# First attention of a decoder: scores from packed fp32r high and low parts, two heads per matmul operand

## The chip, the cores and the metric

The program runs on one core of one Trainium2 chip. The metric is the device time of one execution in microseconds (us), from the first to the last instruction of that core with the little that lies around them. TensorE is written PE, its weight load PEld, VectorE DVE, ScalarE ACT, GpSimd POOL, and SyncE SP; SP issues nearly all DMAs. In the views of the trace, L531 is line 531 of the kernel file.

## What is computed

The reference is a two-layer post-norm decoder over 8 sequences of 128 tokens with 512 features. Each sub-layer is added to its input and normalized. Only the first of the six sub-layers is touched:

```
x = layernorm(x + attn0(x, w_q, w_k, w_v, w_o))     # the change is in here
x = layernorm(x + linear_attention(x, ctx, ctx))
x = layernorm(x + lora_ffn(x))
x = layernorm(x + state_space(x))                   # by far the longest part
x = layernorm(x + attention1(x, ctx, ctx))
x = layernorm(x + routed_ffn(x))

def attn0(x, w_q, w_k, w_v, w_o):                   # 32 heads of 16 features
    q, k, v = (heads(x @ w.T) for w in (w_q, w_k, w_v))
    scores = einsum('bhqd,bhkd->bhqk', q, k) / sqrt(16)
    return concat(softmax(scores) @ v) @ w_o.T
```

All of it is fp32. Where the kernel uses the faster fp32r matmul it splits each operand in a high part (rounded to fp32r) and a low part (the rest), and adds the three products high·high, high·low and low·high.

## The kernel before

`decoder` calls one function per sub-layer, one after the other. `attention0` takes the batch in four pairs of sequences. For each pair it runs three steps.

**Project.** PE turns the pair's x (`enter`), then makes k, q and v with `split_products` (three fp32r matmuls per product). k and q come out transposed, 512 features in four tiles of 128 rows, 256 token columns; each takes 48 matmuls of 256 columns, v takes 24 of 512. ACT copies k to `kT` (L367) and q to `qz` (L373), where the upper and the lower 64 rows go to two copies that are zero elsewhere. DVE multiplies `kT` by four masks (L432) and so makes `km`: in `km[:, j]` only the 16 rows of head j (of four) in each half are left.

**Attend.** There are 16 units per pair (`NU`), each of four heads of one sequence. A unit is one fp32 score matmul of 512 columns (L531: `qz` against the four masked copies of `km`), the maximum and the subtraction on DVE (L455, L457), the exponential on ACT (L390), four transposes on PE (L491), a copy on ACT (L387), and four small matmuls with v of 17 columns (L547). PE works in the order score of unit i, transposes of unit i-2, product with v of unit i-3. Two PSUM banks hold scores (`ring_s`), two hold projections and transposes (`ring_a`). Every fourth unit DVE divides by the sums (`divide`, L442 and L443). In the last pair DVE also takes six statistics of earlier rows (`gather`, L194) between the units.

**Output.** After the attend step PE makes the next pair's projections, then transposes the attention output and multiplies by w_o (24 matmuls of 512 columns); DVE adds the result to `res`.

PE, ACT and DVE run the pairs in a hardware loop of three turns, the last pair is written out. SP only loads x and the weights. At the start the four weights arrive one by one, ACT rounds them and DVE makes their low parts (L414). The order of work is the program's order on each engine; semaphores hold the rest together.

Of the kernel before, what the change touches and what calls it, by code (L numbers as in the profile page):

```python
# [4 lines left out]
F32 = mybir.dt.float32  # L5
F32R = mybir.dt.float32r
# [7 lines left out]
P = 128  # L14
B = 8
D = 512
# [6 lines left out]
DK0 = D // H0  # L23

# [248 lines left out]
def attention0(nc, c, t, res, norm, x, w_attn, later):  # L273
# [4 lines left out]

    with ExitStack() as s:
# [3 lines left out]
        def sem(name):  # L283
            return c.enter_context(nc.semaphore("a_" + name))
# [6 lines left out]
        raw = [sb(f"raw{i}", [P, KT, D]) for i in range(len(ORDER))]  # L291
# [7 lines left out]
        shifted, probs, probsT = sb("shifted", [P, 2, D]), sb("probs", [P, 2, D]), sb("probsT", [P, 2, D])  # L299
        peak = sb("peak", [P, 2, 4])  # L300
        rden = sb("rden", [P, H0 // 2])
        attn = sb("attn", [P, 2, D])
# [5 lines left out]
        x_hi, attn_hi, km_ready = sem("x_hi"), sem("attn_hi"), sem("km")  # L308
# [16 lines left out]
        with nc.Block() as block:  # L325

            @block.sync
            def _(sp):
                sp.dma_start(xin[:, :, :], x[0:2, :, :].rearrange("b t d -> t b d")).then_inc(x_in, 16)
                for i, name in enumerate(ORDER):  # L330
                    sp.dma_start(raw[i][:, :, :], w_attn["qkvo".index(name)].rearrange("(k p) n -> p k n", p=P))\
                        .then_inc(w_in[i], 16)
                sp.dma_start(res[:, :, :], x.rearrange("b t d -> t b d")).then_inc(res_in, 16)

                def load(n):
                    sp.dma_start(xin[:, :, :], x[at(n * 2, 2), :, :].rearrange("b t d -> t b d")).then_inc(x_in, 16)

                ring_s.wait_taken(sp, None, ("x", 1))
                load(1)
                with sp.Fori(0, PAIRS - 2) as it:  # L340
                    ring_s.wait_taken(sp, it, ("x", 1))
                    load(it + 2)
                later.issue(sp)
                sp.wait_ge(res_in, 16)

            @block.gpsimd
            def _(pool):
                nc.gpsimd.memset(qz[:, :, :, :], 0.0).then_inc(set_up, 1)
                nc.gpsimd.memset(va[:, :, :, DK0:], 1.0).then_inc(set_up, 1)

            @block.scalar
            def _(act):
# [10 lines left out]
                def project(it, n):  # L363

                    for half in range(2):
                        bank = ring_a.to_read(act, it, ("k", half))
                        nc.scalar.activation(kT[:, 2 * half:2 * half + 2, :].rearrange("p k n -> p (k n)"),  # L367
                                             bank[:, :], ACT.Copy).then_inc(ring_a.freed, 1)
                    for half in range(2):
                        bank = ring_a.to_read(act, it, ("q", half))  # L370
                        for r in range(2):
                            rows = slice(64 * r, 64 * r + 64)
                            ins = nc.scalar.activation(  # L373
                                qz[rows, r, 2 * half:2 * half + 2, :].rearrange("p k n -> p (k n)"), bank[rows, :], ACT.Copy)
                        ins.then_inc(ring_a.freed, 1)
# [25 lines left out]
                act.wait_ge(set_up, 2)  # L401
# [4 lines left out]
            def _(dve):  # L406
# [21 lines left out]
                def project(it, n):  # L428

                    ring_a.wait_taken(dve, it, ("k", 1))  # L430
# [56 lines left out]
            def _(pe):  # L487
# [34 lines left out]
                def attend(it, enter_next, project_next):  # L522
                    pe.wait_ge(km_ready, nth(it, 4, 3))

                    pe.wait_ge(ring_a.freed, nth(it, NU + 6, 5, 2))
                    for i in range(NU + 3):
                        if i < NU:
                            j, u = divmod(i, 8)
                            e, r = divmod(u, 2)
                            bank = ring_s.to_fill(pe, it, i)  # L530
# [8 lines left out]
                        if i >= 3:  # L539
# [4 lines left out]
                            ring_a.wait_taken(pe, it, n)  # L544
                            for h in range(4):
                                c0 = (4 * (u % 4) + h) * (DK0 + 1)
                                ins = nc.tensor.matmul(bank_o[:, c0:c0 + DK0 + 1],  # L547
                                                       probsT[:, n % 2, h * P:(h + 1) * P], va[:, j, 4 * u + h],
# [15 lines left out]
                run(pe, enter, project, attend)  # L564

# [1710 lines left out]
```

## Time and profile before

| | |
|---|---|
| time, median of 3 runs | 2389.23 us (2387.58 to 2390.7) |
| span of the profiled execution | 2387.9 us |
| PE busy in it | 2246.0 us, 94% |
| DVE, ACT, POOL busy | 69%, 48%, 31% |
| first attention, from the start | about 268 us |
| one of its pairs | about 61.7 us |

The profiled execution is 1.3 us under the median, so it stands for the timed runs. The page gives shares over the whole span; the first attention is its first ninth, and it has to be read by stretches, unit by unit. PE is written as busy whenever a matmul of it is in flight, also where a short matmul waits for its weight load. The start times of two matmuls that follow each other tell more than their durations, since matmuls overlap.

### The profile page before, as it was taken

The page shows a single profiled execution, that of the slowest core. Times are in us where ns is not written, and L with a number is a line of the kernel's source. Part 1 is how long each engine was busy: PE and PEld are TensorE (multiplying, and loading weights), DVE is VectorE, ACT ScalarE, POOL GpSimd, SP SyncE. Part 2 cuts the span into 40 slices and gives each one's busy share as a digit, 9 for nine tenths or more (in the row PEclk, how much of TensorE's full clock was granted, in tenths as well). Part 3 has the DMA queues.
Part 4 walks back from the last instruction along what each step waited for, and adds up shares of the span by engine and source line. Part 5 has one row for each costly group of instructions (what it writes and reads, how often), then busy time and mean ns, then how long its engine had stood idle before and what let it go on. Part 6 is the DMA issues. An engine that isn't in the chain of part 4 may idle for free. (4 is left out here: it accounts for less than half of the span.)

```text
span 2387.9 us, 40030 instructions
## 1 busy us (share of the span) xinstructions
PE 2246.0 (94%) x12992; PEld 1787.2 (75%) x12992; DVE 1645.3 (69%) x2422; ACT 1139.7 (48%) x1639; POOL 751.9 (31%) x516
## 2 busy tenths in 40 slices
PE   7999877899999999999999999999997799999987
PEld 6777765678777777777777777777776688777766
DVE  5445667886786686687687687587596565656567
ACT  4444423564564464464464465365363155445441
POOL 0000022463473363364264265275165100000001
PEclk9999888999999999999999999999997899999988
DMA  3000101110011011011011011011010200010000
GB/s 124 9 18 0 32 26 67 47 54 36 28 54 36 27 54 36 27 54 36 27 44 46 14 54 49 14 54 41 14 46 6 92 1 10 0 40 0 1 1 36
DMA packets 39037, 80.96 MB, mean 34 GB/s; under 512 B 8520, under 2 KB 10184, under 8 KB 38984
## 3 DMA queue, kind: packets, MB, share of 16 engines
q1 hardware_dynamic: 38904, 80.01, 9.6%
q8 instruction: 31, 0.51, 0.1%
q0 software_dynamic: 80, 0.26, 0.0%
q14 instruction: 22, 0.18, 0.0%
HBM read 77.37 MB, written 2.88 MB: 34 GB/s over the span
## 5 line engine op out<-in xcount | busy, mean ns | idle before, releaser
L1293 DVE SCALAR_TENSOR_TENSOR m_conv<-m_x,m_par,m_conv 128x508 f32<-128x508 f32 (+2 forms) x384 | 284.9, 742 | 55.0 <-ACT m_conv L1168 32.1
L1233 ACT ACTIVATE m_decay<-m_decay 128x1024 f32<-128x1024 f32 x128 | 135.8, 1061 | 305.9 <-DVE m_decay L1388 305.9
L1119 POOL TENSOR_TENSOR m_wil<-m_raw_in,m_wih 128x1024 fp32r<-128x1024 f32 x64 | 152.7, 2387 | 275.1 <-ACT m_wih L1161 275.1
L1147 POOL TENSOR_TENSOR m_squares<-m_squares,m_gate 128x512 f32<-128x512 f32 x128 | 217.2, 1697 | 10.0
L222 PE MATMUL m_x<-m_x_high,m_wih 128*128 128x512 f32 x512 | 214.7, 419 | 4.4 <-DVE m_conv L1293 4.4
L1412 DVE TENSOR_TENSOR m_ygl<-m_yg,m_ygh 128x512 fp32r<-128x512 f32 x128 | 88.9, 695 | 181.2 <-ACT m_ygh L1161 180.3
L1379 DVE TENSOR_TENSOR m_decay<-m_decay,m_cb 128x1024 f32<-128x1024 f32 x128 | 163.8, 1280 | 68.8 <-ACT m_decay L1233 68.8
L1141 POOL TENSOR_TENSOR m_yg<-m_yg,m_gate 128x512 f32 (+1 forms) x128 | 172.2, 1345 | 106.2 <-DVE m_yg L1403 106.2
L222 PE MATMUL m_y<-m_woh,m_ygh 128*128 128x512 f32 x512 | 202.7, 396 | 2.2 <-DVE m_ygl L1412 1.4
L222 PE MATMUL m_x<-m_x_high,m_wil 128*128 128x512 f32 x512 | 201.6, 394 | 0.0
L222 PE MATMUL m_x<-m_x_low,m_wih 128*128 128x512 f32 x512 | 201.1, 393 | 0.0
L222 PE MATMUL m_y<-m_wol,m_ygh 128*128 128x512 f32 x512 | 200.3, 391 | 0.0
L222 PE MATMUL m_y<-m_woh,m_ygl 128*128 128x512 f32 x512 | 200.3, 391 | 0.0
L222 PE MATMUL m_g<-m_x_high,m_wih 128*128 128x512 f32 x512 | 199.2, 389 | 0.0
L222 PE MATMUL m_g<-m_x_low,m_wih 128*128 128x512 f32 x512 | 199.2, 389 | 0.0
L222 PE MATMUL m_g<-m_x_high,m_wil 128*128 128x512 f32 x512 | 199.1, 389 | 0.0
L1161 ACT ACTIVATE m_ygh<-m_yg 128x512 fp32r<-128x512 f32 x128 | 80.5, 630 | 241.8 <-PE m_y L222 233.6
L1388 DVE TENSOR_SCALAR m_decay<-m_d 128x1024 f32<-128x1024 f32 x128 | 155.4, 1214 | 5.5 <-DVE m_cb L1305 5.5
L1937 PE MATMUL c_bank<-c_km,c_qz 128*128 128x512 f32 x256 | 140.4, 632 | 2.8 <-DVE c_work L1835 2.5
L1144 POOL TENSOR_TENSOR m_gate<-m_yg 128x512 f32 (+1 forms) x128 | 133.2, 1041 | 18.9 <-POOL m_yg L1141 7.7
L222 PEld LDWEIGHTS m_x<-m_x_high,m_wih 128*128 128x128 f32 x512 | 96.4, 188 | 48.5 <-issue 26.7
L1833 DVE TENSOR_REDUCE c_peak<-c_bank 128x4 f32<-128x512 f32 x128 | 88.0, 688 | 64.4 <-PE c_bank L1937 64.3
(368 smaller groups left out, 5252.7 us busy)
## 6 DMA issues: line engine op xcount, KB each, us to landing
m_raw_in<-in_w_chunks SPq DMA_DIRECT2D x64, 512.0 KB, 3.2
m_raw_out<-in_w_out SPq DMA_DIRECT2D x64, 256.0 KB, 3.4
a_raw<-in_w_attn SPq DMA_DIRECT2D x4, 1024.0 KB, 9.3
m_raw_bc<-in_w_bc SPq DMA_DIRECT2D x8, 512.0 KB, 4.2
m_diff_s<-cs_parts SPq DMA_DIRECT2D x192, 4.0 KB
a_xin<-in_x SPq DMA_DIRECT2D x4, 512.0 KB, 3.3
res<-in_x SPq DMA_DIRECT2D x1, 2048.0 KB, 17.1
l_cin<-in_ctx SPq DMA_DIRECT2D x8, 256.0 KB, 2.8
```

The lines of the kernel that those rows point to most:

```text
L222: ins = nc.tensor.matmul(out, a, b, start=first and k == 0 and m == 0, stop=last and k == n - 1 and m == 2)
L1119: nc.gpsimd.tensor_tensor(dst, src, high_part.bitcast(F32), ALU.subtract).then_inc(done, 1)
L1141: nc.gpsimd.tensor_tensor(y, y, gate[:, i, half], ALU.mult).then_inc(gated, 1)
L1144: nc.gpsimd.tensor_tensor(gate[:, i, half], y, y, ALU.mult).then_inc(squared, 1)
L1147: nc.gpsimd.tensor_tensor(sums, sums, gate[:, i, half], ALU.add).then_inc(summed, 1)
L1233: nc.scalar.activation(decay[:, half], decay[:, half], ACT.Exp).then_inc(decayed, 1)
L1293: ins = nc.vector.scalar_tensor_tensor(out=acc[:, :, d:], in0=bank[:, :, :P - d], scalar=taps(TAPS - 1 - d), in1=acc[:, :, d:], op0=ALU.mu ...
L1379: nc.vector.tensor_tensor(decay[:, half], decay[:, half], cb[:, 4 * half:4 * half + 4, :].rearrange("p b l -> p (b l)").unsqueeze(1) .to_b ...
L1388: nc.vector.tensor_scalar(decay[:, half].rearrange("p h n -> p (h n)"), bank[:, :], 0.0, None, ALU.min).then_inc(ring_d.freed, 1)
L1412: nc.vector.tensor_tensor(ygl[m][:, :, :], yg[:, 4 * m:4 * m + 4, b * P:(b + 1) * P], ygh[m][:, :, :].bitcast(F32), ALU.subtract).then_inc ...
L1833: link(nc.vector.tensor_reduce(peak[:, i % 2], sc, axis=AX.X, op=ALU.max))
L1937: nc.tensor.matmul(bank[:, :].rearrange("p (h k) -> p h k", h=M1), qz[:, r, e, j * P:(j + 1) * P], km[:, :, e, j * P:(j + 1) * P], start=T ...
```

## The change

Only `attention0` is changed. The parts of q and k are kept as fp32r: ACT writes the high part, DVE the low part (PSUM minus high part) into `stage_kh`, `stage_kl`, `stage_qh`, `stage_ql`. SP then copies blocks of 16 rows (one head of one half) by SBUF to SBUF DMAs into `kp` and `qp`, where a head takes 48 rows: high·high, low·high, high·low stand under each other, so one matmul over the rows makes all three products. Two heads (one of each half) share the 128 rows; the keys are block diagonal in them, and the rest is zero. A unit's score matmul of 512 columns in fp32 becomes two of 256 columns in fp32r. The masked copies, `qz`, `kT` and `km` are gone. For each pair there are 24 such DMAs for k and then 24 for q, of 64 KB each (16 rows of 4 runs of 1 KB). PE waits for all of them ahead of the attend step. To make room, two of the raw weights share memory with `kp`, two with the work tiles; POOL clears `qp` and `kp` at the start. The semaphores of this function are cleared and freed at its end, behind which stands one more barrier.

```diff
+QUADS = 4
+ROLES = (("h", "h"), ("l", "h"), ("h", "l"))
...
-        qz, kT = sb("qz", [P, 2, KT, 2 * P]), sb("kT", [P, KT, 2 * P])
-        km = sb("km", [P, 4, KT, 2 * P])
+        stage = {n: sb("stage_" + n, [P, KT, 2 * P], F32R) for n in ("kh", "kl", "qh", "ql")}
+        qp = sb("qp", [P, KT, QUADS, 2 * P], F32R)
...
+        kp = sb("kp", [P, KT, QUADS, 2, 2 * P], F32R)
...
+        PACKED = 16 * 2 * QUADS * len(ROLES)
...
+                def pack(it):
+
+                    for name, done in (("k", k_packed), ("q", q_packed)):
+                        ring_a.wait_taken(sp, it, (name, 1))
+                        if it is not None and name == "k":
+                            ring_s.to_read(sp, it, NU - 1)
+                        for g in range(2):
+                            for c in range(QUADS):
+                                for r, (k_part, q_part) in enumerate(ROLES):
+                                    rows = slice(64 * g + DK0 * r, 64 * g + DK0 * (r + 1))
+                                    dst = kp[rows, :, c, g, :] if name == "k" else qp[rows, :, c, :]
+                                    src = stage[name + (k_part if name == "k" else q_part)]
+                                    sp.dma_start(dst.bitcast(F32), src[64 * g + DK0 * c:64 * g + DK0 * (c + 1), :, :]
+                                                 .bitcast(F32)).then_inc(done, 16)
...
-                nc.gpsimd.memset(qz[:, :, :, :], 0.0).then_inc(set_up, 1)
+                nc.gpsimd.memset(qp[:, :, :, :].bitcast(F32), 0.0).then_inc(set_up, 1)
+                nc.gpsimd.memset(kp[:, 2:, :, :, :].bitcast(F32), 0.0).then_inc(set_up, 1)
+                pool.wait_ge(w_lo, 2)
+                nc.gpsimd.memset(kp[:, :2, :, :, :].bitcast(F32), 0.0).then_inc(set_up, 1)
...
+                    for name, packed in (("k", k_packed), ("q", q_packed)):
+                        if it is not None:
+                            act.wait_ge(packed, n * PACKED)
+                        for half in range(2):
+                            bank = ring_a.to_read(act, it, (name, half))
+                            nc.scalar.activation(stage[name + "h"][:, 2 * half:2 * half + 2, :].rearrange("p k n -> p (k n)"),
+                                                 bank[:, :], ACT.Copy).then_inc(kq_hi, 1)
...
-                    for j in range(4):
-                        nc.vector.tensor_scalar(km[:, j], kT[:, :, :], t["head0"][:, j:j + 1], None, ALU.mult)\
-                            .then_inc(km_ready, 1)
+                    for i, name in enumerate("kq"):
+                        for half in range(2):
+                            bank = ring_a.to_read(dve, it, (name, half))
+                            dve.wait_ge(kq_hi, nth(n, 4, 2 * i + half))
...
-                    pe.wait_ge(km_ready, nth(it, 4, 3))
-
+                    pe.wait_ge(k_packed, nth(it, 1, 0) * PACKED)
+                    pe.wait_ge(q_packed, nth(it, 1, 0) * PACKED)
...
-                            nc.tensor.matmul(bank[:, :].rearrange("p (h k) -> p h k", h=4),
-                                             qz[:, r, e, j * P:(j + 1) * P], km[:, :, e, j * P:(j + 1) * P],
-                                             start=True, stop=True).then_inc(ring_s.filled, 1)
+                            for c in range(2):
+                                ins = nc.tensor.matmul(bank[:, c * 2 * P:(c + 1) * 2 * P].rearrange("p (g k) -> p g k", g=2),
+                                                       qp[:, e, 2 * r + c, toks], kp[:, e, 2 * r + c, :, toks],
+                                                       start=True, stop=True)
+                            ins.then_inc(ring_s.filled, 1)
...
+    nc.clear_and_free_semaphores(own)
+    nc.all_engine_barrier()
```

PE, one unit in the middle of the attend step, before (an L531 row is the score matmul, L491 the transposes, L547 the product with v; REGISTER_ALU rows count a semaphore's value):

```order
L531 MATMUL a_bank0<-a_km,a_qz 128x512
L535 REGISTER_ALU
L491 MATMUL a_bank4<-ident,a_probs 128x128 x4
L70 REGISTER_ALU
L547 MATMUL a_bank2<-a_va,a_probsT 128x17 x4
```

PE, the same unit after (`a_work` holds what were `probs` and `probsT`):

```order
L567 MATMUL a_bank0<-a_kp,a_qp 128x256 x2
L572 REGISTER_ALU
L525 MATMUL a_bank4<-ident,a_work 128x128 x4
L73 REGISTER_ALU
L586 MATMUL a_bank2<-a_va,a_work 128x17 x4
```

The order is the same; only the score matmul is another, two of half the columns in its place.

SP, from the residual's load to the next stage's first load, before:

```order
L333 DMA res<-in_x 128x8x512
L336 DMA a_xin<-in_x 128x2x512
L340 UNCONDITIONAL_BRANCH
L340 ISA
L336 ISA
L336 DMA a_xin<-in_x 128x2x512
L340 REGISTER_ALU
L340 COMPARE_AND_BRANCH
L575 DMA l_cin<-in_ctx 128x512 x2
```

SP, after, from the same load to the first DMAs of the packing:

```order
L343 DMA res<-in_x 128x8x512
L346 DMA a_xin<-in_x 128x2x512
L360 DMA a_kp<-a_stage_kh 16x4x256
L360 DMA a_kp<-a_stage_kl 16x4x256
L360 DMA a_kp<-a_stage_kh 16x4x256 x2
```

SP's loop is written out, and behind each load of x now stand 24 DMAs into `kp` and 24 into `qp`, in one queue; the loads of the next stage (`l_cin`) come behind the fourth packing.

DVE, from the weights' low parts to the first attend step, before:

```order
L414 TENSOR_TENSOR a_wl_k<-a_raw0,a_wh_k 128x2048
L414 TENSOR_TENSOR a_wl_q<-a_raw1,a_wh_q 128x2048
L414 TENSOR_TENSOR a_wl_v<-a_raw2,a_wh_v 128x2048
L414 TENSOR_TENSOR a_wl_o<-a_raw3,a_wh_o 128x2048
L432 TENSOR_SCALAR a_km<-a_kT,head0 128x1024 x4
```

DVE, the same stretch after:

```order
L443 TENSOR_TENSOR a_wl_k<-a_raw0,a_wh_k 128x2048
L443 TENSOR_TENSOR a_wl_q<-a_raw1,a_wh_q 128x2048
L443 TENSOR_TENSOR a_wl_v<-a_work,a_wh_v 128x2048
L443 TENSOR_TENSOR a_wl_o<-a_work,a_wh_o 128x2048
L464 TENSOR_TENSOR a_stage_kl<-a_bank4,a_stage_kh 128x512
L464 TENSOR_TENSOR a_stage_kl<-a_bank5,a_stage_kh 128x512
L464 TENSOR_TENSOR a_stage_ql<-a_bank4,a_stage_qh 128x512
L464 TENSOR_TENSOR a_stage_ql<-a_bank5,a_stage_qh 128x512
```

The four masks of k are replaced by four low parts, which now free the PSUM banks in place of ACT.

## Rows read from the trace of the kernel before

**Rows 1.** Stretches: PE, PEld, DVE, ACT, POOL busy (instructions), clock, DMA share, GB/s.
```profile
10.00:20.00 10.00, 5.48 (x26) 5.51 (x27) 7.21 (x4) 7.44 (x4) 0.00 (x0) 1.00 1.04 390
...
36.00:72.00 36.00, 35.25 (x231) 26.90 (x229) 24.81 (x40) 20.28 (x34) 0.00 (x0) 1.00 0.01 1
...
252.60:255.90 3.30, 3.30 (x32) 3.26 (x31) 0.52 (x1) 1.91 (x4) 0.00 (x0) 1.00 0.00 0
256.00:262.00 6.00, 5.42 (x19) 4.28 (x19) 2.06 (x4) 1.19 (x2) 0.00 (x0) 0.50 0.00 0
```

**Rows 2.** Timeline of PE, one unit: start, length, engine, line, operation, tiles, count.
```profile
41.45 1.10 PE L531 MATMUL a_bank<-a_km,a_qz 128*128 128x512 f32 x2
42.39 0.60 PE L491 MATMUL a_bank<-ident,a_probs 128*128 128x128 f32 x4
42.83 0.96 PE L547 MATMUL a_bank<-a_va,a_probsT 128*128 128x17 f32 x8
43.64 1.10 PE L531 MATMUL a_bank<-a_km,a_qz 128*128 128x512 f32 x2
```

**Rows 3.** Timeline of DVE, units of the first and of the last pair.
```profile
39.10 0.68 DVE L455 TENSOR_REDUCE a_peak<-a_bank 128x4 f32<-128x512 f32 x1
...
40.51 0.68 DVE L455 TENSOR_REDUCE a_peak<-a_bank 128x4 f32<-128x512 f32 x1
...
48.39 0.25 DVE L442 RECIPROCAL a_rden<-a_bank 128x16 f32<-128x16 f32 x1
...
49.16 0.69 DVE L455 TENSOR_REDUCE a_peak<-a_bank 128x4 f32<-128x512 f32 x1
...
224.71 0.68 DVE L455 TENSOR_REDUCE a_peak<-a_bank 128x4 f32<-128x512 f32 x1
...
226.63 0.68 DVE L455 TENSOR_REDUCE a_peak<-a_bank 128x4 f32<-128x512 f32 x1
```

**Rows 4.** Timeline of PE: first k, q, v matmul, first scores, next projection, next scores.
```profile
14.52 0.55 PE L222 MATMUL a_bank<-a_xh,a_wh_k 128*128 128x256 f32 x1 [5.62 <-issue]
...
22.94 0.28 PE L222 MATMUL a_bank<-a_xh,a_wh_q 128*128 128x256 f32 x1
...
28.70 0.40 PE L222 MATMUL a_bank<-a_wh_v,a_xh 128*128 128x512 f32 x1
...
35.10 1.98 PE L531 MATMUL a_bank<-a_km,a_qz 128*128 128x512 f32 x4 [0.77 <-ACT a_va L378]
...
72.16 0.38 PE L222 MATMUL a_bank<-a_xh,a_wh_k 128*128 128x256 f32 x1
...
96.93 1.88 PE L531 MATMUL a_bank<-a_km,a_qz 128*128 128x512 f32 x4
```

**Rows 5.** Timelines of POOL, DVE and ACT: clearing, two low parts, a copy of k.
```profile
3.68 1.80 POOL L348 MEMSET a_qz<- 128x2048 f32 x1 [1.75 <-POOLq L240]
...
8.79 0.69 DVE L419 TENSOR_TENSOR a_xl<-a_bank,a_xh 128x512 fp32r<-128x512 f32 x1 [5.61 <-ACT a_xh L356]
...
14.82 2.29 DVE L414 TENSOR_TENSOR a_wl_q<-a_raw,a_wh_q 128x2048 fp32r<-128x2048 f32 x1 [0.40 <-ACT a_wh_q L400]
...
23.14 0.60 ACT L367 ACTIVATE a_kT<-a_bank 128x512 f32<-128x512 f32 x1 [2.45 <-PE a_bank L222]
```

**Rows 6.** Timeline of SP's queue: DMAs issued one behind the other, with their count.
```profile
4.16 2.39 SPq L331 DMA_DIRECT2D a_raw<-in_w_attn  x4
...
422.19 0.98 SPq L1064 DMA_DIRECT2D m_diff_s<-cs_parts  x3
```

**Rows 7.** The page's DMA issues: count, KB each, median us from issue to landing.
```profile
cs_parts<-m_yg SPq DMA_DIRECT2D x3, 256.0 KB, 2.0
```

**Rows 8.** Timeline of PE: transposes of x, last products with v, transposes of the output.
```profile
69.49 1.04 PE L491 MATMUL a_bank<-ident,a_xin 128*128 128x128 f32 x8
...
254.51 2.38 PE L547 MATMUL a_bank<-a_va,a_probsT 128*128 128x17 f32 x16
256.73 2.09 PE L491 MATMUL a_bank<-ident,a_attn 128*128 128x128 f32 x8
```

More of the change, by code:

```diff
@@ L273, in attention0 @@
 def attention0(nc, c, t, res, norm, x, w_attn, later):
+    own = []
     with ExitStack() as s:
@@ L283, in sem @@
         def sem(name):
-            return c.enter_context(nc.semaphore("a_" + name))
+            own.append(nc.alloc_semaphore("a_" + name))
+            return own[-1]
         banks = [s.enter_context(nc.psum_tensor(f"a_bank{i}", [P, D], F32)) for i in range(8)]
@@ L290, in attention0 @@
         wl = {n: sb(f"wl_{n}", [P, KT, D], F32R) for n in ORDER}
-        raw = [sb(f"raw{i}", [P, KT, D]) for i in range(len(ORDER))]
         xin = sb("xin", [P, 2, D])
@@ L294, in attention0 @@
         oh, ol = sb("oh", [P, KT, 2 * P], F32R), sb("ol", [P, KT, 2 * P], F32R)
-        qz, kT = sb("qz", [P, 2, KT, 2 * P]), sb("kT", [P, KT, 2 * P])
-        km = sb("km", [P, 4, KT, 2 * P])
+        stage = {n: sb("stage_" + n, [P, KT, 2 * P], F32R) for n in ("kh", "kl", "qh", "ql")}
+        qp = sb("qp", [P, KT, QUADS, 2 * P], F32R)
+        with ExitStack() as early:
+            raw = [early.enter_context(nc.sbuf_tensor(f"a_raw{i}", [P, KT, D], F32)) for i in range(2)]
+        kp = sb("kp", [P, KT, QUADS, 2, 2 * P], F32R)
         va = sb("va", [P, 2, H0, DK0 + 1])
-        shifted, probs, probsT = sb("shifted", [P, 2, D]), sb("probs", [P, 2, D]), sb("probsT", [P, 2, D])
+        work = sb("work", [P, 4, 2, D])
+        shifted, probs, probsT, attn = (work[:, i] for i in range(4))
+        raw += [work[:, 2 * i:2 * i + 2].rearrange("p a b n -> p (a b) n") for i in range(2)]
         peak = sb("peak", [P, 2, 4])
         rden = sb("rden", [P, H0 // 2])
-        attn = sb("attn", [P, 2, D])
         NU = 16
@@ L336, in load @@
                     sp.dma_start(xin[:, :, :], x[at(n * 2, 2), :, :].rearrange("b t d -> t b d")).then_inc(x_in, 16)
+                def pack(it):
[11 more added lines that the diff above has]
+                                                 .bitcast(F32)).then_inc(done, 16)
                 ring_s.wait_taken(sp, None, ("x", 1))
                 load(1)
-                with sp.Fori(0, PAIRS - 2) as it:
+                sp.wait_ge(set_up, 4)
+                pack(None)
+                for it in range(PAIRS - 2):
                     ring_s.wait_taken(sp, it, ("x", 1))
                     load(it + 2)
+                    pack(it)
+                pack(PAIRS - 2)
                 later.issue(sp)
@@ L363, in project @@
                 def project(it, n):
[L365 to L375, printed above, removed]
+                    for name, packed in (("k", k_packed), ("q", q_packed)):
[5 more added lines that the diff above has]
+                                                 bank[:, :], ACT.Copy).then_inc(kq_hi, 1)
+                    ring_a.wait_taken(act, it, ("q", 1))
                     for j in range(2):
@@ L428, in project @@
                 def project(it, n):
-                    ring_a.wait_taken(dve, it, ("k", 1))
-                    for j in range(4):
-                        nc.vector.tensor_scalar(km[:, j], kT[:, :, :], t["head0"][:, j:j + 1], None, ALU.mult)\
-                            .then_inc(km_ready, 1)
+                    for i, name in enumerate("kq"):
+                        for half in range(2):
+                            bank = ring_a.to_read(dve, it, (name, half))
+                            dve.wait_ge(kq_hi, nth(n, 4, 2 * i + half))
+                            part = slice(2 * half, 2 * half + 2)
+                            nc.vector.tensor_tensor(
+                                stage[name + "l"][:, part, :].rearrange("p k n -> p (k n)"), bank[:, :],
+                                stage[name + "h"][:, part, :].rearrange("p k n -> p (k n)").bitcast(F32), ALU.subtract)\
+                                .then_inc(ring_a.freed, 1)
                 def attend(it, enter_next, project_next):
@@ L544, in attend @@
                             ring_a.wait_taken(pe, it, n)
+                            e, r = divmod(u, 2)
                             for h in range(4):
-                                c0 = (4 * (u % 4) + h) * (DK0 + 1)
+                                head = 8 * e + 4 * (h % 2) + 2 * r + h // 2
+                                c0 = head % 16 * (DK0 + 1)
                                 ins = nc.tensor.matmul(bank_o[:, c0:c0 + DK0 + 1],
-                                                       probsT[:, n % 2, h * P:(h + 1) * P], va[:, j, 4 * u + h],
+                                                       probsT[:, n % 2, h * P:(h + 1) * P], va[:, j, head],
                                                        start=True, stop=True)
```

6 lines of the change are left out of this document (4 added, 2 removed).

## The prediction

> **What bounds the kernel now.** The page puts PE at 94% of the span, but a share over six sub-layers says nothing on the one that is changed, so I read the first attention by stretches. From 36 to 72 us, the first pair's attend step, PE is busy for 35.25 of 36 us, DVE for 24.81, ACT for 20.28, at the full granted clock of 2.4 GHz [rows 1]: PE binds there. The timeline of PE then gives the price of a unit by start times. The fp32 score matmul takes 42.39 - 41.45 = 0.94, the four transposes 0.44, the products with v 0.81, together 2.19 us [rows 2]; sixteen make 35.04 of the 37.06 us between the first scores at 35.10 and the next projection at 72.16 [rows 4]. The reader should see there that no waiting stands between these rows. DVE needs 1.41 us for a unit when it doesn't wait, 0.77 more where it divides, and 1.92 in six units of the last pair [rows 3]. Between two attend steps PE is also full: 96.93 - 72.16 = 24.77 us for projections, transposes and the output product [rows 4].
>
> **What the change saves.** The new score of a unit is two fp32r matmuls of 256 columns. The first q projection has 48 of just that kind, from 22.94 to 28.70 [rows 4], 0.12 us each, so 0.24 stands where 0.94 stood. PE would need 0.24 + 0.44 + 0.81 = 1.49 a unit. Then DVE is next: 16 x 1.41 + 3 x 0.77 = 24.9 us against the 35.04 of PE. With the old ends of the step (about 0.5 us ahead of DVE's first unit, 4 behind its last) the attend step would last 29.4 in place of 37.06 us, 7.7 less per pair; about 5.3 less in the last pair, whose six slower units DVE has to do. That is the whole gain, 28 us, and only if the clock stays at 2.4 GHz and the operands are there in time.
>
> **What it adds ahead of the scores.** Now PE's attend step begins with a wait for 48 DMAs, and behind that wait stands everything PE has left in the pair. The chain: PE ends k, ACT writes the high part of its second half (0.60, as the copy that began at 23.14), DVE takes the low part (a PSUM operand of 512, 0.69) [rows 5], and with some 0.2 of hand-overs SP starts 1.7 us after the last k matmul. ACT's and DVE's own instructions cost nothing: four copies in place of six, four subtractions of 0.69 in place of four mask products, both beside PE's projections. POOL's clearing is hidden as well: 2048 elements a row take 1.80, so three of 4096 take 3.6 each; two end near 11, the third starts when the low part of w_q ends at 17.1 and ends near 21 [rows 5], ahead of SP's first packing at 24.6. If it were late, the first pair would start late by as much.
>
> SP then issues 24 DMAs for k and 24 for q; q's parts are long there when k's are issued. What one DMA costs in such a row, no row shows: 16 rows of an SBUF tile to 16 other rows. The low bound is the issue alone: three small DMAs in 0.98 us, 0.33 each [rows 6]. The high bound takes the rate of a load to 128 rows, 390 GB/s [rows 1], and lets it fall with the rows reached: 16 of 128 give 49 GB/s, 64 KB in 1.34 us. I take 0.60: four DMAs of the same form (four runs a row), queued in one go while the data set the pace, took 2.39 us [rows 6]. They are the nearest in form and in having a queue behind them, though eight times as many rows. The last lands 2.0 us after its issue, as SBUF to DRAM stores do [rows 7]. Packing so takes 48 x 0.60 + 2.0 = 30.8 us. The Trainium skill, "SBUF — State Buffer", section on the DMA port swizzle, says that 16 neighbouring partitions reach four of sixteen ports and measured 104 GB/s; an estimate from that is 0.63 us for 64 KB, and by it the time below would rise by 4 x 48 x 0.03, about 6 us. No row here shows it.
>
> First pair: k ends at 22.94, SP starts at 24.65, all is packed at 55.45. Scores began at 35.10, so this is 20.35 us late. PE has v to do meanwhile (5.5 us) and then nothing.
>
> **The clock.** After 252.6 to 255.9, a stretch in which PE was busy throughout but with transposes and products with v alone (the 254.51 row), the granted clock fell to 0.50, 1.2 GHz [rows 1, 8]: light matmuls didn't hold it. There eight transposes last 2.09 where they last 1.04 at the full clock [rows 8]. A PE that waits for packing for 13 to 20 us will start the scores at 1.2 GHz, and the new unit lies between the old unit (held) and that tail (fell), with 0.24 us of dense matmul in place of 0.94. I take it that the clock doesn't come back inside the attend step. A unit is then 2 x 1.49 = 2.98 us of PE, more than before. The step grows by 16 x (2.98 - 2.19) = 12.6, and by 0.9 for the eight transposes of x inside it: 13.5 us. DVE's 1.41 is hidden again. The next projection begins at 1.2 GHz too and regains the full clock on the way: the first k projection took 22.94 - 14.52 = 8.42 us where 48 such matmuls take 5.76 [rows 4], though the view reads 1.00 for the clock there [rows 1]; so 2.7 more.
>
> Later pairs, counted from the projection's start: k ends at 5.76 + 2.7 = 8.5, SP starts at 10.2, all is packed at 41.0. Scores began at 24.77, so they come 16.2 late (13.5 of it PE idle), and 29.7 us are lost with the step's 13.5. The last pair has no x to turn, and its tail already ran at 1.2 GHz, so about 28.
>
> Sum: 20.35 + 13.5 = 33.9, twice 29.7, and 28 make 121; the extra barrier and the clearing of semaphores, which end the function, I put at 1 (0.3 to 2; no row has both). Everything later is unchanged. The span becomes 2387.9 + 122 = 2510; the median lies 1.3 over the profiled span, so 2511.
>
> With 0.45 or 0.75 per DMA it is 4 x 48 x 0.15 = 29 us less or more, 2482 or 2540; with the low bound 2459, with the high one 2653.
>
> **The rivals.** *The clock holds.* A page's rule would have it so: the Trainium skill, "TensorE: Matmul & The Clock Gate", section on why this matters for your kernels, asks that TensorE be kept busy without gaps and then promises the full clock. Against it stands the stretch that was busy for 3.30 of 3.30 us and still lost the clock. As a mechanism here: the attend step regains 2.4 GHz soon after the stall and is 7.7 us shorter, while packing stays slow. Then the first pair loses 20.35 - 7.7 = 12.7, the next two 7.5 + 30.8 - 24.77 - 7.7 = 5.8 each, the last 8.2: 2389 + 34 = 2423.
>
> *Packing hides, so the kernel is faster.* In the later pairs PE has 24.77 us; less 7.5 until SP starts and 2.0 for landing, 15.3 are left for 48 DMAs. At 0.32 us each or less, PE never waits, the clock holds, and 7.7, 7.7 and 5.3 are saved; the first pair loses 7.4 by its wait and gains 7.7. At 0.33, with the 0.5 a pair that are then over, the total is 20 less: 2370. For it: 0.33 is a pitch that SP has shown. Against it: those DMAs were of 4 KB, these are of 64. If the first pair's wait alone drops the clock, that pair loses 21, the second gains 4.5, the rest as before: 2394, no change.
>
> *The copies go at the rate of their rows* (up to 1.34 us): 2540 to 2653, at 1.2 GHz.
>
> *The score matmul isn't cheaper than the fp32 one.* It would cost up to 0.7 a unit, 45 us more in all. Against it: the q projection's matmuls are the same form; I give it nothing.
>
> **How the numbers follow.** Forecast (0.45 to 0.75 per DMA, 1.2 GHz in the attend steps, 2482 to 2540): 0.62. Same, but under 0.45 (2459 to 2482): 0.12. Over 0.75: 0.07. Clock holds in spite of the waits (2423): 0.07. No change (2394): 0.05. Faster (2370): 0.07. The range 2400 to 2550 leaves out the last two and most of the copies over 0.75, under 0.2 together. A change of 0.2%, about 5 us, is what a measurement of this kernel can tell from none. Faster 0.07, the same 0.05, slower 0.88.
>
> **What would show it.** SP's timeline gives the pitch of the L360 DMAs: 0.6, or not. PE's idle time ahead of L567 should be 13 to 20 us per pair, ended by a DMA into `qp`. The granted clock should be 0.50 over the attend steps, transposes start 0.21 apart there and a unit lasts about 3.0. L567 should show 0.12 between starts at the full clock. Behind the first attention all stretches should have their old length. I am wrong if the queue takes more than one DMA per 0.45 us, or if the clock stays up; both together turn the sign.

## The result and the profile after

The changed kernel takes 2497.8 us (2489.8 to 2513.5) beside 2389.5 us (2387.6 to 2390.7) for the kernel before: ratio 1.0464, interval 1.0443 to 1.0485. Its profiled execution has a span of 2492.3 us, 104.4 more than before. Below, an execution more than 1.5% longer than the shortest of its kernel stays out of the ratio, and the profiles of `e1_pack_once` and `e9_one_product` are of such executions.

The page of the changed kernel: busy time of PE, its clock in 40 slices, and the packing DMAs with their size and the time to landing.

```profile
PE 2273.8 (91%) x12992; PEld 1844.7 (74%) x12992; DVE 1644.2 (66%) x2422; ACT 1134.0 (46%) x1631; POOL 760.4 (31%) x518
...
PEclk8586768899999999999999999999999889999998
...
a_kp<-a_stage_kh SPq DMA_DIRECT2D x64, 64.0 KB, 2.6
a_qp<-a_stage_qh SPq DMA_DIRECT2D x64, 64.0 KB, 2.5
```

All that is new lies in the first six slices. The timeline of PE there: the first scores of each pair (L567), one unit at each clock level, the next projection (L225), and the last pair's transposes of the output (L525).

```profile
58.20 1.22 PE L567 MATMUL a_bank<-a_kp,a_qp 128*128 128x256 f32 x4 [22.82 <-DMA a_qp<-a_stage_ql]
...
65.16 0.77 PE L567 MATMUL a_bank<-a_kp,a_qp 128*128 128x256 f32 x2
65.73 1.06 PE L525 MATMUL a_bank<-ident,a_work 128*128 128x128 f32 x4
66.57 1.73 PE L586 MATMUL a_bank<-a_va,a_work 128*128 128x17 f32 x8
68.14 0.78 PE L567 MATMUL a_bank<-a_kp,a_qp 128*128 128x256 f32 x2
...
109.31 0.56 PE L225 MATMUL a_bank<-a_xh,a_wh_k 128*128 128x256 f32 x1
...
152.71 0.79 PE L567 MATMUL a_bank<-a_kp,a_qp 128*128 128x256 f32 x2 [16.38 <-DMA a_qp<-a_stage_ql]
...
159.07 0.48 PE L567 MATMUL a_bank<-a_kp,a_qp 128*128 128x256 f32 x2
159.39 0.60 PE L525 MATMUL a_bank<-ident,a_work 128*128 128x128 f32 x4
159.82 0.96 PE L586 MATMUL a_bank<-a_va,a_work 128*128 128x17 f32 x8
160.63 0.48 PE L567 MATMUL a_bank<-a_kp,a_qp 128*128 128x256 f32 x2
...
182.67 0.39 PE L225 MATMUL a_bank<-a_xh,a_wh_k 128*128 128x256 f32 x1
...
222.84 0.57 PE L567 MATMUL a_bank<-a_kp,a_qp 128*128 128x256 f32 x1 [15.21 <-DMA a_qp<-a_stage_ql]
...
272.57 0.36 PE L225 MATMUL a_bank<-a_xh,a_wh_k 128*128 128x256 f32 x1
...
312.93 0.77 PE L567 MATMUL a_bank<-a_kp,a_qp 128*128 128x256 f32 x2 [15.42 <-issue]
...
356.45 2.09 PE L525 MATMUL a_bank<-ident,a_work 128*128 128x128 f32 x8
```

The same stretches as in [rows 1], one row per attend step (busy time and instructions of PE, PEld, DVE, ACT, POOL, then the granted clock):

```profile
60.00:106.00 46.00, 45.40 (x212) 45.07 (x213) 22.77 (x37) 19.96 (x33) 0.00 (x0) 0.50 0.00 1
...
159.00:182.00 23.00, 22.78 (x205) 22.69 (x205) 18.48 (x33) 16.21 (x30) 0.00 (x0) 1.00 0.00 0
223.00:269.00 46.00, 44.82 (x209) 44.20 (x210) 23.60 (x38) 18.80 (x31) 0.00 (x0) 0.50 0.00 0
...
313.00:356.00 43.00, 41.28 (x222) 39.55 (x223) 26.70 (x44) 18.51 (x32) 0.00 (x0) 0.62 0.03 9
```

| pair | 1 | 2 | 3 | 4 | sum |
|---|---|---|---|---|---|
| PE idle ahead of the scores, before | 0.8 | 0 | 0 | 0 | 0.8 |
| the same, after | 22.8 | 16.4 | 15.2 | 15.4 | 69.8 |
| attend step, before | 37.1 | 37.0 | 37.0 | 36.3 | 147.3 |
| the same, after | 51.1 | 30.0 | 49.7 | 43.5 | 174.3 |

A step runs from the first score to the next projection, in the last pair to the output's transposes. So 69.0 us came from waiting and 27.0 from the steps. The three projections behind steps are 2.6 longer in all (the first of them 27.0 in place of 24.8), the first pair's ends 1.1 later, the last output is 0.4 longer, the added barrier is some 0.5, and what follows the first attention is 3.8 longer. Together that is the 104.4 us. The table also shows what no share of the span shows: the second step, at 2.4 GHz from 158.4 on, is 7 us shorter than before, the first and third, at 1.2 GHz, are 13 to 14 us longer.

### The profile page after: what moved, and what is told of

The parts are those of the page before. It is cut to its first block and busy times, and to the rows that moved or that the text cites. A ratio compares the mean times of both kernels' runs of the same rounds, so it can differ in the third digit from the quotient of the medians.

```text
span 2492.3 us, 40258 instructions
## 1 busy us (share of the span) xinstructions
PE 2273.8 (91%) x12992; PEld 1844.7 (74%) x12992; DVE 1644.2 (66%) x2422; ACT 1134.0 (46%) x1631; POOL 760.4 (31%) x518
## 5 line engine op out<-in xcount | busy, mean ns | idle before, releaser
L225 PE MATMUL m_x<-m_x_high,m_wih 128*128 128x512 f32 x512 | 215.0, 420 | 4.4 <-DVE m_conv L1334 4.4
L225 PE MATMUL m_y<-m_woh,m_ygh 128*128 128x512 f32 x512 | 203.2, 397 | 2.0 <-DVE m_ygl L1453 1.4
L225 PE MATMUL m_x<-m_x_high,m_wil 128*128 128x512 f32 x512 | 201.5, 394 | 0.0
L225 PE MATMUL m_x<-m_x_low,m_wih 128*128 128x512 f32 x512 | 201.5, 394 | 0.0
L225 PE MATMUL m_y<-m_wol,m_ygh 128*128 128x512 f32 x512 | 200.6, 392 | 0.0
L225 PE MATMUL m_y<-m_woh,m_ygl 128*128 128x512 f32 x512 | 200.4, 391 | 0.0
L225 PE MATMUL m_g<-m_x_low,m_wih 128*128 128x512 f32 x512 | 199.3, 389 | 0.0
L225 PE MATMUL m_g<-m_x_high,m_wih 128*128 128x512 f32 x512 | 199.3, 389 | 0.0
L225 PE MATMUL m_g<-m_x_high,m_wil 128*128 128x512 f32 x512 | 199.2, 389 | 0.0
L832 POOL TENSOR_TENSOR res<-f_xs,f_bias 128x512 f32 (+1 forms) x8 | 12.6, 1580 | 421.5 <-DVE f_xs L213 421.5
L225 PEld LDWEIGHTS m_x<-m_x_high,m_wih 128*128 128x128 f32 x512 | 96.4, 188 | 48.7 <-issue 26.7
```

The lines of the kernel that those rows point to most:

```text
L225: ins = nc.tensor.matmul(out, a, b, start=first and k == 0 and m == 0, stop=last and k == n - 1 and m == 2)
```

## The experiments

The changed kernel raises two questions: what sets the pace of the packing, and whether it is the waiting that costs the clock. The first four runs change the packing DMAs alone.

**Half the bytes.** `e3_half_bytes`:

```diff
-dst = kp[rows, :, c, g, :] if name == "k" else qp[rows, :, c, :]
+dst = kp[rows, :2, c, g, :] if name == "k" else qp[rows, :2, c, :]
```

> The same 48 packing DMAs per pair, each with 2 of the 4 feature tiles: 16 rows of 2 runs of 1 KB, 32 KB in place of 64 KB (the scores of the other two tiles are left out of the computation, their operands stay zero). In the changed kernel SP's pitch is 0.64 us and PE waits 22.8, 16.4, 15.2 and 15.4 us ahead of the four attend steps. Theory A, the data sets the pitch: 0.32 us, the first packing ends near 42, PE waits about 7 us in the first pair and 0 to 1 in the later ones. Theory B, a DMA has a fixed price: pitch 0.64 and the waits as they were.

**Twice the rows at the same bytes.** `e5_rows32`; source and target also take two feature tiles in place of four:

```diff
-rows = slice(64 * g + DK0 * r, 64 * g + DK0 * (r + 1))
+rows = slice(64 * g + 32 * (r % 2), 64 * g + 32 * (r % 2) + 32)
```

> 48 DMAs of 64 KB and of 64 runs of 1 KB as in the changed kernel, but each over 32 rows of 2 runs in place of 16 rows of 4 (the operands hold other rows than the scores need). Theory A, the rows that a copy reaches set its rate: pitch 0.32 us, PE waits about 7 us in the first pair and 0 to 1 in the later ones. Theory B, the bytes or the number of runs set it: pitch 0.64, waits of 22.8 and 15 to 16 us as in the changed kernel.

**A quarter of the runs.** `e6_long_runs`:

```diff
-qp = sb("qp", [P, KT, QUADS, 2 * P], F32R)
+qp = sb("qp", [P, QUADS, KT, 2 * P], F32R)
-kp = sb("kp", [P, KT, QUADS, 2, 2 * P], F32R)
+kp = sb("kp", [P, QUADS, 2, KT, 2 * P], F32R)
```

> The packed tiles are laid out with the feature tiles innermost, so each row of a copy is one run of 4 KB on both sides: the same 48 DMAs, 16 rows and 64 KB, but 16 runs in place of 64. Theory A, rows reached or bytes set the pitch: 0.64 us and the waits of PE unchanged. Theory B, the number of runs sets it: pitch well under 0.64, down to 0.33 if the issue is then the bound, and PE's waits fall to about 7 us in the first pair and near 0 in the later ones.

Timeline of SP's queue (start, length, DMAs, count), first the changed kernel:

```profile
28.56 1.24 SPq L360 DMA_DIRECT2D a_kp<-a_stage_kh  x2
29.84 0.59 SPq L360 DMA_DIRECT2D a_kp<-a_stage_kl  x1
```

Half the bytes:

```profile
28.50 1.23 SPq L360 DMA_DIRECT2D a_kp<-a_stage_kh  x2
29.77 0.59 SPq L360 DMA_DIRECT2D a_kp<-a_stage_kl  x1
```

32 rows:

```profile
28.70 1.25 SPq L360 DMA_DIRECT2D a_kp<-a_stage_kh  x2
30.00 0.60 SPq L360 DMA_DIRECT2D a_kp<-a_stage_kl  x1
```

Runs of 4 KB:

```profile
28.65 1.22 SPq L360 DMA_DIRECT2D a_kp<-a_stage_kh  x2
29.91 0.59 SPq L360 DMA_DIRECT2D a_kp<-a_stage_kl  x1
```

Two DMAs take 1.28, 1.27, 1.30 and 1.26 us from start to start: 0.64 each, with 64 or 32 KB, 16 or 32 rows, 64, 32 or 16 runs. PE's waits are as in the changed kernel (22.0, 15.6, 14.6, 14.7 with half the bytes). Their times were 2497.7, 2526.4 and 2498.7 us, one execution each. So each issue has its own price on SP, and in these shapes neither bytes nor rows nor runs set it.

**Two queues.** `e4_two_queues`; here `copies` issues the twelve DMAs of one half of the rows, the first call from SP, the others from ACT (k's behind its copies of q, q's behind those of v):

```diff
+copies(sp, name, done, 0)
...
+copies(act, "k", k_packed, 1)
 ring_a.wait_taken(act, it, ("q", 1))
...
+copies(act, "q", q_packed, 1)
```

> The copies into the lower 64 rows are issued by SP, those into the upper 64 rows by ACT (k's after ACT's last copy of q, q's after the copies of v). Theory A, each queue is held up by the few rows that its copies reach: both queues keep 0.64 us side by side, the first packing ends near 50, PE waits about 14 us in the first pair and 6 in the later ones. Theory B, both queues share one limit of 64 KB in 0.64 us: the pitch of each doubles to about 1.3 while both run, and PE waits 20 us and more in the first pair, 13 to 16 in the later ones.

Timelines of SP's and of ACT's queue, in a stretch in which both issue:

```profile
32.09 0.59 SPq L341 DMA_DIRECT2D a_kp<-a_stage_kl  x1
32.73 0.60 SPq L341 DMA_DIRECT2D a_kp<-a_stage_kh  x1
...
33.68 1.26 ACTq L341 DMA_DIRECT2D a_kp<-a_stage_kh  x2
34.97 0.62 ACTq L341 DMA_DIRECT2D a_kp<-a_stage_kl  x1
```

ACT needs 0.65 each (33.68 to 34.97 for two), and SP kept its 0.64 beside it (32.09 to 32.73). The first wait fell to 12.8 us, near theory A's 14: two issuers have two paces. But ACT issues 24 DMAs now, and behind them stands its own work. Timeline of PE, the next output product:

```profile
127.17 0.77 PE L225 MATMUL a_bank<-a_wh_o,a_oh 128*128 128x512 f32 x1 [10.98 <-DVE a_ol L454]
```

PE waits 11 us there in place of ahead of the scores, because the high part of the attention output stood behind ACT's queue. So the later scores start without a wait right ahead of them and, after 3.5 us and more of output product at 2.4 GHz, at that clock. It falls again 3.0 to 3.2 us into each of these steps, as in the second pair's, which began at 134.5:

```profile
138.00:185.00 47.00, 47.00 (x223) 46.91 (x222) 22.61 (x37) 19.97 (x33) 0.00 (x0) 0.50 0.00 0
```

The time was 2504 in one execution, no better.

**No waiting in the later pairs.** `e1_pack_once`:

```diff
 load(it + 2)
-pack(it)
-pack(PAIRS - 2)
...
-pe.wait_ge(k_packed, nth(it, 1, 0) * PACKED)
+pe.wait_ge(k_packed, PACKED)
```

> Only the first pair packs; the later pairs take the first pair's packed q and k for their scores (their own packing is left out of the computation), so PE waits in the first pair alone. Theory A, the wait is what drops the clock: the first attend step runs at 1.2 GHz or regains the clock late (up to 51 us), the later ones at 2.4 GHz and last about 29.5 us in place of 37 before the change (some 32 in the last pair), and the time is about 2412. Theory B, the lighter attend step loses the clock by itself, wait or no wait: the later steps last 45 to 50 us, time about 2470.

It took 2425.7, 2445.8, 2472.3 and 2472.5 us; ratio 1.019, interval 1.0155 to 1.0226. Neither the 2412 of theory A nor a gain is there in any of them. Timeline of PE at the start of the second step:

```profile
135.78 0.63 PE L565 MATMUL a_bank<-a_kp,a_qp 128*128 128x256 f32 x4
138.27 0.50 PE L565 MATMUL a_bank<-a_kp,a_qp 128*128 128x256 f32 x2 [1.86 <-DVE a_work L489]
139.01 0.65 PE L523 MATMUL a_bank<-ident,a_work 128*128 128x128 f32 x4 [0.23 <-ACT a_work L417]
```

and the stretch behind it:

```profile
141.00:182.00 41.00, 41.00 (x195) 41.00 (x194) 19.70 (x33) 17.07 (x28) 0.00 (x0) 0.50 0.00 0
```

PE comes from the output product at 2.4 GHz, nothing is waited for but the start-up of DVE and ACT, and the clock falls at 140.2, 4.4 us into the step, which takes 50.1 us, as theory B had it. So no wait for DMAs is needed to lose the clock, as the later pairs of `e4_two_queues` show too. In the two shorter executions, of which there is no trace, fewer steps can have lost it: the mean granted clock is 0.952 and 0.944 there, and 0.932 in the longer ones.

**Filling the wait.** `e2_fill`:

```diff
+def fill(n):
+    for i in range(n):
+        nc.tensor.matmul(banks[0][:, 0:2 * P], wh["k"][:, i % KT, 0:P], xh[:, i % KT, :], start=True, stop=True)
...
+ring_s.to_fill(pe, it, 0)
+fill(110)
 pe.wait_ge(k_packed, nth(it, 1, 0) * PACKED)
...
+fill(65)
```

The last line stands ahead of the first pair's step and makes its 175.

> The changed kernel with fp32r matmuls whose results are not used (256 columns, 0.12 us each) ahead of PE's wait for the packing: 175 in the first pair (21 us), 110 in each later one (13 us). The scores can't start earlier, so 70 us of waiting stay, filled or not. Theory A, the idle PE loses the clock: now it is 2.4 GHz over all four attend steps, 29.5 us each (32 in the last), and the time is about 2432. Theory B, the lighter step loses it by itself: the clock falls inside the steps, and the time is 2470 to 2515.

It took 2498.4 us (2492.8 to 2501.8), as the changed kernel. Stretches of the filled first wait and of the step behind it:

```profile
36.00:56.00 20.00, 20.00 (x168) 19.84 (x166) 0.00 (x0) 0.00 (x0) 0.00 (x0) 1.00 0.66 97
59.00:109.00 50.00, 48.63 (x227) 48.05 (x227) 25.00 (x40) 20.60 (x34) 0.00 (x0) 0.50 0.00 1
```

The matmuls held the clock over the wait. It fell at 59.0, just ahead of the first scores (59.2), and within 2.2 us of the start of the other steps; in the second and the fourth it came back soon. PE had 2 to 3 us without work between the last of them and the scores, so this run alone doesn't tell a gap from a light step. It shows that a wait filled up to there bought nothing.

**More work per unit.** `e10_once_twice` (from `e1_pack_once`) and `e11_twice` (from the changed kernel) have the same edit:

```diff
-for c in range(2):
+for c in (0, 1, 0, 1):
     ins = nc.tensor.matmul(bank[:, c * 2 * P:(c + 1) * 2 * P].rearrange("p (g k) -> p g k", g=2),
```

> Packing in the first pair alone, as in the run before (the later pairs' own packing is left out), and every score matmul issued twice into the same bank, so that PE has 0.24 us more to do in each unit. Theory A, the added work does nothing but cost: the later steps stay at 1.2 GHz, as they were in the profile of that run, and get 16 times 0.48 us longer, time 2465 to 2490. Theory B, the clock falls because PE's work in the step is too light: with more of it the later steps hold 2.4 GHz and last 30 to 33 us, and the time falls to 2395 to 2425, below the 2425 to 2472 of the same kernel with less work.

It took 2400.3, 2412.8 and 2413.8 us, one more 2439.2; ratio 1.0139, interval 1.0097 to 1.0181. Ranked by length, each is 25 to 59 us below its counterpart without the added work, and three of four lie in theory B's 2395 to 2425. But the intervals of the two ratios overlap, so the gain is likely and not certain. The second step's stretch:

```profile
117.00:148.00 31.00, 29.60 (x256) 28.70 (x255) 24.36 (x40) 19.96 (x34) 0.00 (x0) 1.00 0.00 0
```

That step takes 32.2 us where the traced `e1_pack_once` had 50.1. PE's wait for DVE at the start is still 1.38 us; what is added is work around it.

> The changed kernel, all its packing and waiting included, with every score matmul issued twice into the same bank. Theory A: the clock is at 1.2 GHz when the scores start and stays there, each step is 16 times 0.48 us longer, about 58 us, and the time 2520 to 2550. Theory B, the light work keeps the clock down: with more of it the clock returns some microseconds after the wait and holds, the four steps last 33 to 38 us, and the time falls to 2440 to 2465, the waits of 70 us being left.

It took 2499.9 us (2474.9 to 2501.1); ratio 1.0431, interval 1.039 to 1.0471. Stretches of the first step and of most of the second:

```profile
59.00:115.00 56.00, 55.25 (x261) 54.95 (x260) 25.37 (x40) 20.82 (x34) 0.00 (x0) 0.50 0.01 2
...
166.00:192.00 26.00, 26.00 (x232) 25.94 (x232) 19.12 (x32) 17.03 (x29) 0.00 (x0) 1.00 0.00 0
```

Neither theory: from the low level two of four steps came back (165.6 and 339.6), two stayed. In these traces the work that goes with a held clock doesn't reliably bring it back.

**The same parts without DMAs.** `e7_engines` starts from the kernel before. ACT and DVE write 64 rows away from where they read: q's high part twice (`qh`), its low part once (`ql`), and in `kd` k's high part above its low part; DVE masks the heads.

```diff
+for part in (qh, ql):
+    ins = nc.tensor.matmul(bank[:, :].rearrange("p (h k) -> p h k", h=4),
+                           part[:, r, e, j * P:(j + 1) * P], km[:, r, :, e, j * P:(j + 1) * P],
+                           start=part is qh, stop=part is ql)
...
+nc.vector.tensor_scalar(km[:, r, j], kd[:, r, :, :].bitcast(F32), t["head0"][:, j:j + 1], None, ALU.mult)
```

> The same high and low parts without any packing DMA: ACT and DVE write them 64 rows apart (q's high part twice, its low part; k's high part over its low part), DVE masks k's heads (8 products of 0.75 us), and a unit's score is two fp32r matmuls of 512 columns on the same keys, about 0.46 us in place of 0.94. PE needs 1.71 a unit, DVE 1.41 and every fourth time 0.77 more. Theory A, no wait, so the clock holds: an attend step of about 29.4 in place of 37 us, 5 less in the last pair, and the time about 2361. Theory B, the lighter step loses the clock by itself: a unit takes 3.4 us, a step about 56, time 2440 to 2465.

It took 2374.1 us, nine of twelve executions 2372.2 to 2374.2, three 2399.7 to 2402.4; ratio 0.9961, interval 0.9931 to 0.9991. Timeline of PE, one unit:

```profile
101.16 0.49 PE L568 MATMUL a_bank<-a_km,a_qh 128*128 128x512 f32 x1
101.48 0.39 PE L568 MATMUL a_bank<-a_km,a_ql 128*128 128x512 f32 x1
101.71 0.60 PE L526 MATMUL a_bank<-ident,a_work 128*128 128x128 f32 x4
102.15 0.96 PE L585 MATMUL a_bank<-a_va,a_work 128*128 128x17 f32 x8
102.96 0.48 PE L568 MATMUL a_bank<-a_km,a_qh 128*128 128x512 f32 x1
```

and the stretch of that step:

```profile
95.00:127.00 32.00, 30.55 (x232) 27.22 (x231) 24.88 (x41) 19.95 (x34) 0.00 (x0) 1.00 0.00 0
```

The score costs 0.55, the unit 1.80 where 1.71 was expected, the step 32.1 us where it was 37.0. 4.9 a pair is less than the 7.7 expected, and the first scores come 3.1 us later than before, since DVE's low parts hold up the first q projection.

`e8_engines2` lets POOL make the low part of w_o:

```diff
+nc.gpsimd.tensor_tensor(wl["o"][:, :, :], raw[3][:, :, :], wh["o"][:, :, :].bitcast(F32), ALU.subtract)
```

> The version without packing DMAs, with the low part of w_o made by POOL in place of DVE, whose low parts of k held up the first q projection (PE waited 2.5 us there and the clock fell for 3.4 us). The rest is unchanged: attend steps of 32 us at 2.4 GHz, unit 1.80 us on PE. The time should fall by 1.5 to 3 us, to about 2371; if w_o's low part was not what held the first pair up, it stays at 2374.

It took 2374.9 us (twelve executions: seven from 2371.2 to 2375.5, four near 2386, one 2400.4); ratio 0.9961, interval 0.9938 to 0.9984. In its profile the first scores come 2.5 us earlier and so does the end of the first attention, but at the start of the fourth sub-layer the lead is gone, and at the end it is 1.4 us behind. From the last output product to the fourth sub-layer it took 121.0 us where `e7_engines` took 118.5, with the same work; why wasn't found. Nothing was won in the time, though the cause in the first pair was the right one.

**The light unit without DMAs.** `e9_one_product` (from `e8_engines2`):

```diff
-for part in (qh, ql):
+for part in (qh,):
```

> The version without packing DMAs, but with one score matmul of 512 columns a unit in place of two (the products with q's low part are left out). It has no wait and no packing; PE's work a unit falls to about 1.5 us, as in the changed kernel, so that DVE binds. Theory A, only a waiting PE loses the clock: 2.4 GHz throughout, a step of about 29.5 us, time 2360 to 2368. Theory B, the light unit loses the clock by itself: some or all attend steps at 1.2 GHz and 45 to 50 us long, time 2400 to 2450.

Four executions took 2375.7 to 2380.2 us, three 2442.4 to 2445.3; ratio 0.9963, interval 0.9948 to 0.9977. Timeline of PE near the start of the second step, and the stretch behind it, both in one of the longer executions:

```profile
115.13 0.49 PE L574 MATMUL a_bank<-a_km,a_qh 128*128 128x512 f32 x1 [1.87 <-DVE a_work L497]
```

```profile
117.00:160.00 43.00, 43.00 (x191) 40.62 (x191) 20.43 (x34) 18.33 (x32) 0.00 (x0) 0.50 0.00 0
```

There the clock fell 2.8, 4.1, 4.3 and 4.5 us into the four steps. What the shorter executions look like inside wasn't seen.

**Filling the start of the step alone.** `e12_fill_start` (from `e9_one_product`):

```diff
+if 1 <= i <= 3:
+    bank = ring_o.to_fill(pe, it, 1)
+    for _ in range((6, 2, 1)[i - 1]):
+        nc.tensor.matmul(bank[:, :], wh["k"][:, 0, 0:P], wl["k"][:, 0, :], start=True, stop=True)
```

> The version with one score matmul a unit (the products with q's low part are left out), and nine matmuls of 512 columns whose results are not used among the first four scores of each attend step, where PE otherwise waits 1.9 us for DVE and ACT to start up. Theory A, it is the start of the step that loses the clock, and the light unit behind it can hold it: 2.4 GHz over the first three steps, 29.5 to 30.5 us each, the last 31 to 34, time 2358 to 2372, without executions at 2440. Theory B, the light unit can't hold the clock: it falls inside the steps, 2376 to 2445 as without the added matmuls.

All five executions took 2375.0 to 2379.3 us; ratio 0.9948, interval 0.9935 to 0.9962. Stretches of the second and the last step:

```profile
90.00:118.00 28.00, 27.23 (x217) 24.86 (x215) 23.32 (x40) 18.94 (x34) 0.00 (x0) 1.00 0.00 0
...
207.00:245.00 38.00, 38.00 (x171) 36.18 (x171) 19.27 (x33) 14.75 (x25) 0.00 (x0) 0.50 0.00 1
```

With nine matmuls ahead of the fifth score the first three steps run at 2.4 GHz, 29.2, 29.6 and 29.6 us each. So the light unit can hold the clock, as it did without added work to the end of the second step of the changed kernel (158.4 to 182.7). The start is where it is lost: in every trace here in which a step of the first three pairs began at 2.4 GHz and lost it, that was within 4.7 us of its first score.

That the nine matmuls are what held it isn't shown. The four shorter executions of `e9_one_product` took 2375.7 to 2380.2 us without them, at the same mean granted clock (0.964 to 0.967 in both), so those seem to have kept the clock as well. Its three longer ones took some 65 us more; three steps of 50 us in place of 29.5 would be 62. That none of five executions was long here, where three of seven were, can be chance.

In the last pair the clock fell at 206.6, 8.3 us in, where DVE's six statistics slow the units; more filling wasn't tried there. That step took 47 us, which keeps the time above theory A's 2372.

## Why the prediction was right, and where not

**The time.** 2511 was forecast, 2498 measured, inside the forecast's own 2482 to 2540. That it came so near is in part luck, as errors went against each other: the waits were 8 us longer than forecast and what follows the first attention 4 us longer, the steps were 26 us and the warm-up of the projections 5 us shorter.

**The packing on the path: right in size, wrong in reason.** The pitch is 0.64 where 0.60 was taken, which is 8 us over four pairs; landing took 2.4 to 2.7 for 2.0. But the row that it was taken from was read as DMAs "queued in one go while the data set the pace" [rows 6]. The page of the kernel before shows that the data can't have: these are 1 MB each and landed 9.3 us (median) after their issue, while all four were issued within 2.4.

```profile
a_raw<-in_w_attn SPq DMA_DIRECT2D x4, 1024.0 KB, 9.3
```

So no issue in that row waited for the data of the one ahead of it, and for the packing the runs with other bytes, rows and runs show that SP's issue sets it. That 0.60 was near has another reason than the one given. The bound that lets the rate fall with the rows reached was no bound of this. The estimate of 0.63 from the Trainium skill, "SBUF — State Buffer", section on the DMA port swizzle, agrees with 0.64 by accident: by it 32 KB, or 64 KB over 32 rows, should have taken about half, and the trace shows 0.64 for both. The Trainium skill, "Perfetto Trace Analysis", section "Optimizing DMA Performance", says how this is to be seen: an issuing engine's track that is solid with DMA slices is descriptor generation, not data movement. The trace agrees (slices of 0.59 with 0.04 between them). The Trainium skill says there too that large descriptors are what matter then; here they didn't, 4 KB runs left the pitch at 0.64. The Trainium skill, "Perfetto Trace Analysis", section "DMA Optimizations", adds that balancing the DMAs over issuing engines may help in this case. The trace agrees for the issue (0.64 on SP and 0.65 on ACT, side by side), though the time didn't fall.

**The unit at 1.2 GHz: right in sum.** 2.98 us (65.16 to 68.14) where 2.98 was worked out; the score took 0.57 in place of 0.48, the transposes and products 2.41 in place of 2.50.

**"I take it that the clock doesn't come back inside the attend step": this step failed.** It did so in the second pair, 5.7 us into the step, and for 10 us in the fourth. Two of the four steps grew by 14.1 and 12.8, near the 13.5 of the forecast, one shrank by 7.0 and one grew by 7.2: 27.0 in place of 53. Which steps come back can't be read off the program: in `e3_half_bytes` and `e6_long_runs`, with the same waits, it was the first pair that recovered, and in `e5_rows32` none, at 2526 us. The warm-up of the next projection, 2.7 in each of three pairs, was paid once, with 2.2.

**The cause of the low clock was told too narrowly.** The prediction let the wait drop it. In the changed kernel it did: the clock fell inside each wait (at 39.0, 141.4, 209.6 and 301.8 us), and the scores start at 1.2 GHz behind it. But `e1_pack_once` and the later pairs of `e4_two_queues` lose the clock in the step itself, in its first microseconds. What decides there whether it is lost stays open: `e9_one_product` has the same start in every execution, and its times fall into two groups. With this falls a premise of the rival "packing hides, so the kernel is faster": it assumed that a PE that never waits keeps the clock. The run nearest to it, with no wait in three pairs, is 1.9% slower than before. The other rule weighed, that a PE kept busy has the full clock, was rightly distrusted: in the second step of `e1_pack_once` PE was busy for 41.00 of 41.00 us at 0.50. `e2_fill` is no test of it, as PE stood for 2 to 3 us ahead of the scores. The Trainium skill, "TensorE: Matmul & The Clock Gate", section "A second HAM failure mode: psum-queue depth-cycling", tells of a kernel that is alike, where PE idles briefly between groups of matmuls while it cycles through PSUM banks, and changes between its two clocks. The start-up in `e1_pack_once` agrees in that the clock fell right behind idle times of 1.86 and 0.23 us; that these are the reason isn't shown.

**The saving: a term was too small.** Two matmuls of 256 columns cost 0.32 from their start to the transposes (159.07 to 159.39), not 0.24: the 0.12 of the projection [rows 4] was read from matmuls that follow matmuls of their own kind. At 2.4 GHz the unit is therefore 1.56 on PE, and sixteen of them (25.0) take as long as DVE's (24.9). In `e7_engines` 0.09 of the same kind is the whole difference between 1.71 and 1.80. The last pair's 5.3 isn't what its own terms give either: 7.7 less six times 0.51 (1.92 in place of 1.41) is 4.6.

**"Everything later is unchanged": not quite.** It was 3.8 us longer, 3.2 of it in the state space, whose work is the same. The kernel before itself varies from 2387.3 to 2392.7 us, and `e8_engines2` lost a lead of 2.5 us, so a few microseconds there can't be put down to an edit.

## What to carry to other kernels

Count small DMAs before their bytes: 48 issues at 0.64 us are 31 us, with 32 KB each as with 64, and when an engine can write the same rows it does so beside other work. A cheaper matmul can cost more than it saves where PE loses its clock at the start of a step, as the longer executions of `e9_one_product` did (2442 to 2445 us): look at the granted clock in the first microseconds of each step. Whether filling them with work helps isn't settled here. The better form of this change is the one by engines, 0.4% faster than before on the mean, about 17 us (0.7%) in nine of twelve executions.

## What was not expected of the hardware

A DMA from SBUF to SBUF took 0.64 us to issue on SP or ACT in every shape tried, and four of 1 MB from DRAM went at 0.60, while three of 4 KB from DRAM go at 0.33 [rows 6]; why these are cheaper wasn't tried. The same program loses the clock at the start of a step in one execution and seems to keep it in the next: `e9_one_product` took 2375.7 to 2380.2 us or 2442.4 to 2445.3. And added matmuls whose results nobody uses may have made a kernel faster: a mean of 2436 us for the two shorter executions of `e1_pack_once` beside 2409 for the three shorter ones of `e10_once_twice`.
